# Attention's scores in four quarters of TensorE's array: 64-row keys, 256 query columns, two banks for both groups of heads

## The chip, the cores and the metric

The kernel runs on one core of a Trainium2 chip, in one launch. The metric is the device time of the whole program in microseconds. Three runs of the kernel before took 1055.68, 1055.91 and 1056.14 us; the median is 1055.91 us.

## What is computed

The reference takes x of 2 x 2048 rows of 256 numbers and computes three blocks in a row, each with a residual:

```python
x = x + 0.5 * ffn(layernorm(x))     # router, two of four experts a row, layernorm
x = x + attn(layernorm(x))
x = x + 0.5 * ffn(layernorm(x))     # the same weights again
```

The middle block is a linear attention with 16 heads of 16 dims: Q, K and V are projected, Z is the running sum over rows of the outer products of V and K, and Y is each row's Q times its Z; Y is projected by Wo. There is no softmax. The expert block sends each row to its two best experts of four.

## The kernel before

**Stages.** The program has a stage for the weights and the routing of the first expert block, the first expert block (`mixture(0)`), attention, and the second expert block (`mixture(1)`). Each engine has its own list of instructions in program order, and semaphores connect them. Attention runs from about 405 to 705 us of the span.

**Tiles of attention.** The 4096 rows are 32 tiles of 128 rows (NT = 32), the first 16 of batch 0. Four tiles make a block (TB = 4, eight blocks), for which queries, keys and values are projected together. Each engine's `attention()` has a loop over the tile c; I call one turn a pass, and t = c % 4 its place in the block. A tile is worked as two halves of 64 rows (CH = 64): the running sum (`state`, `zst`) serves the rows before the half, and within the half a 64 x 64 block of scores with a causal mask serves the rest. The 16 heads are two groups m of 8 (KC = 2, HPC = 8), 128 dims each. All operands are split in a high and a low part of 16 bits, and `split_product` makes a product of three matmuls (high x high, high x low, low x high; lines 2040 to 2042).

**The scores.** `scores(c, m)` (line 2083) multiplies the keys of one half, 128 dims x 64 rows, with the queries of that half, expanded to 8 heads x 64 rows = 512 columns. The expanded queries `qx` are zero outside of a head's own 16 dims. SP writes them by eight DMAs a tile (`expand`, line 529), after VectorE's `query_low`. The two halves go to the lower and the upper 64 partitions of the bank m, so that group 0 has bank 0 and group 1 has bank 1. Before it writes, `scores(c, m)` waits until the mask of the tile before has read bank m (line 2089).

**What reads them.** VectorE's `mask_scores(c, m)` (line 1358) multiplies the bank with the mask `causal` and writes `sm`; ScalarE's `score_high` (line 1704) makes the high part, GpSimd's `score_low` (line 754) the low part, and TensorE's `outputs(c)` uses both. `mask_scores(c, m)` is at its place in VectorE's list among many other things: the layernorm of rows for the second expert block, the sums of the first one's last rows, and the splitting of the next block's queries, keys and values.

**The order on TensorE** (line 2158). In pass c: `scores(c+1, 0)`, `y_T(c-1)`, `scores(c+1, 1)`, `project(c-1)`, `keys_values(c, 1)`, then `outputs(c)` and `keys_values(c+1, 0)`, with the next block's work at places set by t: `projected(n+1, 1)` at the end of t = 0, `projected(n+1, 0)` before outputs in t = 1, `keys_T` before and `values` after outputs in t = 2, `rows_out_T` at the end of t = 3. `y_T` turns the output of the tile before, ScalarE's `yT_copy` (line 1720) brings it to SBUF, and `project` (line 2147) multiplies it with Wo; from c = 10 on `project` is preceded by routers of the second expert block's rows.

**The other lists.** ScalarE: `yT_copy(c-1)` stands first in pass c, behind `query_high` at the end of t = 1 and `key_high` at the end of t = 0. VectorE: `mask_scores(c+1, 0)` stands first, behind `query_low` at the end of t = 1; then `update_x(c-1)` once project is done, `mask_scores(c+1, 1)`, `state(c+1, 0)`; `value_low` follows in t = 3, and the first `keys_values` of a block waits for it. GpSimd scatters the second expert block's rows in the passes 20 to 30, and the second block's first load waits for the last scatter.

Of the kernel before, what the change touches and what calls it, by code (L numbers as in the profile page):

```python
# [5 lines left out]
ALU = mybir.AluOpType  # L6
# [3 lines left out]
F16 = mybir.dt.float16  # L10
# [4 lines left out]
P = 128  # L15
# [5 lines left out]
S_SHIFT = 2.0 ** -19  # L21
# [9 lines left out]
def macaron_kernel(nc, x, Wq, bq, Wk, bk, Wv, bv, Wo, bo, router_w, rn_g, rn_b, w1, ln_g, ln_b, w2, on_g, on_b, out):  # L31
    NB, T, D = x.shape
    E, _, H = w1.shape
    NT = NB * T // P
    KC = D // P
# [5 lines left out]
    HPC = P // HD  # L41
    CH = P // 2
# [20 lines left out]
    with ExitStack() as ctx:  # L63
        def sb(name, shape, dt=F32):
            return ctx.enter_context(nc.sbuf_tensor(name, shape, dt))
# [5 lines left out]
        bank = [banks[:, i] for i in range(8)]  # L71
# [121 lines left out]
        bqk = sb("bqk", [P, 2, KC])  # L193
        bvB = sb("bvB", [P, D])
        boB = sb("boB", [P, D])
        causal = sb("causal", [P, CH])
        sameh = sb("sameh", [P, P])


# [115 lines left out]
        def wait(eng, s, value):  # L315
            if value > 0:
                eng.wait_ge(s, value)
# [69 lines left out]
        def logit_bank(O):  # L387
            if O // GO == 2:
                return bank[5][:, D + 48 * (O % 2):2 * D]
            return bank[7] if O % 2 == 0 else bank[6]  # L390


        def last_part(t):
# [167 lines left out]
        def _(pool):  # L561
# [28 lines left out]
            pool.memset(causal[:, :], 1.0)  # L590
            step(pool.memset(sameh[:, :], 1.0))
            for r in range(2):
                rows = slice(r * CH, (r + 1) * CH)
                step(pool.affine_select(out=causal[rows, :], in_=causal[rows, :], compare_op=ALU.is_ge, fill=0.0,
                                        base=0, pattern=[[1, CH]], channel_multiplier=-1))
            sameh_v = sameh[:, :].rearrange("p (j d) -> p j d", d=HD)
            for base, jd, cm in ((0, -HD, 1), (HD - 1, HD, -1)):
                step(pool.affine_select(out=sameh_v, in_=sameh_v, compare_op=ALU.is_ge, fill=0.0,
# [193 lines left out]
        def _(dve):  # L792
# [565 lines left out]
            def mask_scores(c, m):  # L1358
                wait(dve, a_s, KC * c + (m + 1))
                wait(dve, a_sl, KC * (c - 1) + (m + 1))  # L1360
                dve.scalar_tensor_tensor(out=sm[:, m], in0=bank[m][:, :].rearrange("p (j t) -> p j t", t=CH),  # L1361
                                         scalar=S_SHIFT, in1=causal[:, :].unsqueeze(1).to_broadcast([P, HPC, CH]),
                                         op0=ALU.mult, op1=ALU.mult).then_inc(a_sm, 1)

            def update_x(c):
# [5 lines left out]
            def state(c, half):  # L1371
                wait(dve, a_y, c - 1)
                wait(dve, a_dz, 2 * c + half)
                if half == 0 and c % GT == 0:
                    dve.memset(zst[:, c % 2, 0], 0.0).then_inc(a_z, 1)
                    return
                dve.scalar_tensor_tensor(out=zst[:, c % 2, half], in0=bank[2][:, 0:D].rearrange("p (c v) -> p c v", c=KC),
                                         scalar=S_SHIFT, in1=sameh[:, :].unsqueeze(1).to_broadcast([P, KC, P]),
                                         op0=ALU.mult, op1=ALU.mult).then_inc(a_z, 1)

            def attention():
                ktok_low(0)
                values(0)
                value_low(0)
                state(0, 0)
                state(0, 1)
                for m in range(KC):
                    mask_scores(0, m)
                for c in range(NT):
                    n, t = c // TB, c % TB  # L1390
                    more, next_block = c + 1 < NT, n + 1 < NBLK
                    if more:
                        mask_scores(c + 1, 0)
                    if t == 0 and next_block:
                        hT_low(n + 1)
                    if c > 0:
                        wait(dve, a_wo, c)
                        if octet_in(c, 0) is not None:
                            logits(octet_in(c, 0))
                        if octet_in(c, 2) is not None:  # L1400
                            place(octet_in(c, 2))
                        update_x(c - 1)
                    if more:
                        mask_scores(c + 1, 1)
                        state(c + 1, 0)
                    if t == 2 and next_block:
                        ktok_low(n + 1)
                    if t == 3 and next_block:
                        value_low(n + 1)
                    if t == 0 and n + 2 < NBLK:  # L1410
                        x_stats(n + 2)
                    if leaving(c - 3) is not None:
                        token_out(leaving(c - 3))
                    if leaving(c - 1) is not None:
                        token_sum(leaving(c - 1))
                    if quad_in(c - 2) is not None:
                        quad_factors(quad_in(c - 2))
                    for i in rows_taken(c - 1):
                        row_low(i)
                    if quad_in(c) is not None:  # L1420
                        quad_norm(quad_in(c))
                    if octet_in(c, 1) is not None:
                        choose(octet_in(c, 1))
                    if c == LOGITS_IN[-1] + 2:
                        tables(2)
                    if c == LOGITS_IN[-1] + 4:
                        positions(2)
                        gates(2)
                    if more:
                        state(c + 1, 1)  # L1430
                    if t == 1 and next_block:
                        query_low(n + 1)
                    if t == 2 and next_block:
                        values(n + 1)
                twice_low(NP)
                variances(NP)
                twice_low(NP + 1)
                std_parts(NP)
                update_x(NT - 1)
# [333 lines left out]
        def _(pe):  # L1773
# [264 lines left out]
            def split_product(o, lhs, rhs, start, stop, **kw):  # L2038
                (lh, ll), (rh, rl) = lhs, rhs
                pe.matmul(o, lh, rh, start=start, stop=False, **kw)  # L2040
                pe.matmul(o, lh, rl, start=False, stop=False, **kw)  # L2041
                return pe.matmul(o, ll, rh, start=False, stop=stop, **kw)  # L2042
# [40 lines left out]
            def scores(c, m):  # L2083
                n, t = c // TB, c % TB
                if m == 0:
                    if t == 0:
                        wait(pe, a_kl, n + 1)
                    wait(pe, a_qx[c % 2], NX * (c // 2 + 1))
                wait(pe, a_sm, KC * (c - 1) + (m + 1))
                for half in range(2):  # L2090
                    rows = slice(half * CH, (half + 1) * CH)
                    cols = slice(t * P + half * CH, t * P + (half + 1) * CH)
                    last = split_product(bank[m][rows, :].rearrange("p (j t) -> p j t", t=CH),
                                         (kp[:, n % 2, m, 0, cols], kp[:, n % 2, m, 1, cols]),
                                         (qx[:, c % 2, :, m, 0, rows], qx[:, c % 2, :, m, 1, rows]),
                                         True, True)
                last.then_inc(a_s, 1)


# [56 lines left out]
                last.then_inc(a_wo, 1)  # L2156

            def attention():
                for m in range(KC):
                    scores(0, m)  # L2160
                keys_values(0, 0)
                rows_out_T(1)
                for c in range(NT):
                    n, t = c // TB, c % TB
                    if c + 1 < NT:
                        scores(c + 1, 0)
                    if c > 0:
                        y_T(c - 1)
                    if c + 1 < NT:
                        scores(c + 1, 1)  # L2170
                    if c > 0:
                        project(c - 1)
                    if c + 1 < NT:
                        keys_values(c, 1)
                    if t == 1 and n + 1 < NBLK:
                        projected(n + 1, 0)
                    if t == 2 and n + 1 < NBLK:
                        keys_T(n + 1)
                    outputs(c)
                    if c + 1 < NT:  # L2180
                        keys_values(c + 1, 0)
                    if t == 0 and n + 1 < NBLK:
                        projected(n + 1, 1)
                    if t == 2 and n + 1 < NBLK:
                        values(n + 1)
                    if t == 3 and n + 2 < NBLK:
                        rows_out_T(n + 2)
                first_e.append(expert(NP))
                grams(NP, first_e[0])
                y_T(NT - 1)  # L2190
                project(NT - 1)
# [32 lines left out]
```

## Time and profile before

| what | value |
|---|---|
| median of three runs | 1055.91 us |
| span of the profiled execution | 1051.4 us |
| TensorE matmuls (PE), busy | 841.4 us, 80% |
| VectorE (DVE), busy | 725.2 us, 69% |
| GpSimd (POOL), busy | 561.5 us, 53% |
| ScalarE (ACT), busy | 502.8 us, 48% |
| attention (405 to 705 us): PE, DVE, POOL, ACT busy | 260.3, 218.0, 211.3, 176.6 of 300 us |
| granted TensorE clock, whole span | 0.922 |
| granted TensorE clock, 405 to 705 us | 0.96 |

The profiled execution's own time is its span; what lies around it isn't in the profile. PE is TensorE's matmul stream, PEld its weight loads. A matmul counts as busy from its start to its modelled end, and the next one starts long before that end, so a busy PE is not a PE at its peak. A granted clock of 1.0 is 2.4 GHz, 0.5 is 1.2 GHz. In rows of the timeline, the number in square brackets is the time that the engine sat idle before the instruction, and behind the arrow stands what ended it. A count as x2 means that so many like instructions are merged in one row: the two halves of a score stand as x2 for each of its three lines.

### The profile page before, as it was taken

The numbers are of one execution on the slowest core, as the hardware profiler recorded it, in microseconds if no ns is written. First come the engines' busy times: TensorE is split into PE (matmuls) and PEld (weight loads), VectorE is DVE, ScalarE is ACT, GpSimd is POOL, SyncE is SP. The second block draws the span as 40 slices with busy tenths as digits, with TensorE's granted clock in tenths as the row PEclk, the third lists the DMA queues.
The fourth block names the chain that finished last, engine by engine and source line by source line (L and its number), as shares of the span: only waits on it lengthen the run. The fifth ranks groups of instructions, "written<-read, shape, count | busy, mean of one in ns | idle before, by whom it ended". The sixth has DMA issues, their size and how long they took to land.

```text
span 1051.4 us, 26787 instructions
## 1 busy us (share of the span) xinstructions
PE 841.4 (80%) x8660; PEld 653.3 (62%) x8660; DVE 725.2 (69%) x2097; ACT 502.8 (48%) x950; POOL 561.5 (53%) x633
## 2 busy tenths in 40 slices
PE   2570499999999997888889889874999999999600
PEld 1460288887888785555546556553888888888500
DVE  5577677678788764589788865844776775777345
ACT  3563156433444563656666565432664333444311
POOL 4256232672456562687786475681326723555374
PEclk9975699999999998999999999986999999999855
DMA  9053574675666611112222112137346656665353
GB/s 315 22 176 109 134 180 100 183 191 160 142 157 161 147 62 39 45 33 55 51 52 52 32 47 53 54 128 186 95 111 179 193 140 164 166 159 152 110 151 110
DMA packets 191147, 126.06 MB, mean 120 GB/s; under 512 B 126374, under 2 KB 180906, under 8 KB 190634
## 3 DMA queue, kind: packets, MB, share of 16 engines
q1 hardware_dynamic: 177746, 89.72, 32.6%
q0 software_dynamic: 12288, 33.57, 10.7%
q8 instruction: 79, 1.29, 0.5%
q10 hardware_dynamic: 984, 1.07, 0.3%
q14 instruction: 50, 0.40, 0.1%
HBM read 50.89 MB, written 47.19 MB: 93 GB/s over the span
## 4 chain that ended last, share of the span: by engine, by line
PE 42%; POOL 16%; issue 14%; DVE 11%; DMA 6%; SPq 6%; ACT 5%; ACTq 0%; DVEq 0%; POOLq 0%
POOL slots_in L620 6%; PE banks L1950 4%; PE banks L1951 4%; PE banks L1952 4%; PE banks L1935 4%; PE banks L1936 4%; PE banks L1937 4%; POOL area L710 3%; PE banks L1911 2%; SPq L535 2%; DMA area<-slots_out,pos 2%; POOL area L757 2%; PE banks L1912 2%; PE banks L2040 2%; SPq L478 2%
## 5 line engine op out<-in xcount | busy, mean ns | idle before, releaser
L628 POOL TENSOR_TENSOR stds<-vare,expo 128x4 f32<-128x4 f32 x76 | 80.3, 1056 | 218.4 <-DVE vare L941 217.9
L1950 PE MATMUL banks<-w2all,area 128*128 x608 | 166.1, 273 | 4.0 <-DVE area L955 4.0
L1935 PE MATMUL banks<-area,w1h 128*128 128x256 f16 x608 | 166.9, 274 | 0.6 <-DVE area L955 0.6
L1936 PE MATMUL banks<-area,w1h 128*128 128x256 f16 x608 | 166.7, 274 | 0.0
L1937 PE MATMUL banks<-area,w1l 128*128 128x256 f16 x608 | 166.6, 274 | 0.0
L1951 PE MATMUL banks<-w2all,area 128*128 x608 | 165.7, 273 | 0.0
L1952 PE MATMUL banks<-w2all,area 128*128 x608 | 165.7, 273 | 0.0
L955 DVE SCALAR_TENSOR_TENSOR area<-banks,area 128x512 f16<-128x512 f32 x152 | 104.4, 687 | 66.0 <-ACT area L1491 65.9
L1491 ACT ACTIVATE area<-banks 128x512 f16<-128x512 f32 x152 | 89.8, 591 | 112.4 <-PE banks L1937 111.0
L620 POOL DMA_INDIRECT slots_in<-area,spos x96 | 101.9, 1061 | 52.6 <-issue 25.9
L757 POOL TENSOR_TENSOR area<-area 128x512 f16<-128x512 f32 x64 | 79.7, 1255 | 83.8 <-ACT area L1707 83.6
L644 POOL DMA_INDIRECT area<-slots_out,pos x96 | 96.3, 1003 | 27.5 <-issue 21.8
L1499 ACT ACTIVATE area<-banks,stds 128x256 f32<-128x256 f32 x152 | 71.1, 468 | 79.2 <-PE banks L1952 79.1
L1911 PE MATMUL banks<-gramh,area 128*128 x304 | 75.7, 285 | 36.8 <-DMA area<-slots_in 30.7
L2040 PE MATMUL banks<-area 64*128 64x32 f16 (+1 forms) x766 | 73.7, 224 | 30.3 <-DMA area<-area 10.2
L2040 PEld LDWEIGHTS banks<-area 64*128 64x128 f16 (+1 forms) x766 | 39.1, 96 | 60.9 <-issue 27.6
L1912 PE MATMUL banks<-graml,area 128*128 x304 | 75.5, 285 | 0.0
L927 DVE SCALAR_TENSOR_TENSOR area<-area 128x512 f32<-128x512 f16 x76 | 51.9, 683 | 33.2 <-DMA area<-slots_in 33.2
L1707 ACT ACTIVATE area<-area 128x512 f16<-128x512 f32 x64 | 40.1, 628 | 70.3 <-DVE area L1361 67.1
L2042 PE MATMUL banks<-area 64*128 64x32 f16 (+1 forms) x766 | 73.5, 220 | 0.0
L2041 PE MATMUL banks<-area 64*128 64x32 f16 (+1 forms) x766 | 72.9, 220 | 0.0
L1950 PEld LDWEIGHTS banks<-w2all,area 128*128 128x128 f16 x608 | 59.3, 97 | 16.7 <-issue 5.0
(279 smaller groups left out, 2203.9 us busy)
## 6 DMA issues: line engine op xcount, KB each, us to landing
area<-slots_in SPq DMA_DIRECT2D x76, 256.0 KB, 3.2
slots_out<-area SPq DMA_DIRECT2D x152, 128.0 KB
X<-in_L_attn_x_dram SPq DMA_DIRECT2D x8, 512.0 KB, 8.1
slots_in<-zrow SPq DMA_DIRECT2D x16, 256.0 KB, 2.5
area<-area SPq DMA_DIRECT2D x256, 16.0 KB
out_dram<-X SPq DMA_DIRECT2D x32, 128.0 KB, 2.6
area<-slots_in SPq DMA_TRANSPOSE x152
area<-in_L_ffn_w_dram SPq DMA_DIRECT2D x4, 512.0 KB, 12.9
```

The costliest lines, as they stand in the source:

```text
L620: pool.indirect_dma_start(slots_in[G % 2], bass.IndirectOffsetOnAxis(spos[:, O % 2, k, j:j + 1], 0), rows_of(i).rearrange("p c d -> p (c d ...
L757: pool.tensor_tensor(shl[:, c % 2, 1, m], sm[:, m], shl[:, c % 2, 0, m], ALU.subtract).then_inc(a_sl, 1)
L955: dve.scalar_tensor_tensor(out=Rl[:, p % 2, ms].rearrange("p m t -> p (m t)"), in0=bank[k][:, :], scalar=0.0, in1=Rh[:, p % 2, ms].rearran ...
L1911: pe.matmul(o, a[:, c], gramh[c][:, bass.ds(e, 1), :], start=(c == 0), stop=False)
L1912: last = pe.matmul(o, a[:, c], graml[c][:, bass.ds(e, 1), :], start=False, stop=(c == KC - 1))
L1935: pe.matmul(o, w1h[c][m][:, bass.ds(e, 1), :], a[:, c], start=(c == 0), stop=False)
L1936: pe.matmul(o, w1h[c][m][:, bass.ds(e, 1), :], a[:, KC + c], start=False, stop=False)
L1937: last = pe.matmul(o, w1l[c][m][:, bass.ds(e, 1), :], a[:, c], start=False, stop=(c == KC - 1))
L1950: pe.matmul(o, Rh[:, p % 2, k, rows], w2h[k][:, bass.ds(e, 1), :], start=(k == 0), stop=False)
L1951: pe.matmul(o, Rh[:, p % 2, k, rows], w2l[k][:, bass.ds(e, 1), :], start=False, stop=False)
L1952: last = pe.matmul(o, Rl[:, p % 2, k, rows], w2h[k][:, bass.ds(e, 1), :], start=False, stop=(k == HC - 1))
L2040: pe.matmul(o, lh, rh, start=start, stop=False, **kw)
```

## The change

The scores of one group m are computed in four quarters of the array. A quarter takes 64 of the 128 dims (r = 0, 1: four heads each) and one half of the tile's rows, so that its queries are 4 heads x 64 rows = 256 columns; the columns of `qx` that are zero for these dims are no longer multiplied. The quarters with r = 0 write to bank 0 and those with r = 1 to bank 1, in the first 256 columns of each, for both groups m. So both groups use the same two half banks, `scores(c, m)` waits for the mask that came last (`KC * c + m`), and on TensorE `scores(c+1, 1)` moves from its place before `project` to behind `keys_values(c, 1)`. `mask_scores` reads both half banks in one instruction, against a mask that is now 256 columns wide and of 16 bits. In the start, `scores(0, 1)` and the second mask move in the same way.

```diff
-        causal = sb("causal", [P, CH])
+        causal = sb("causal", [P, D], F16)
...
+        def score_part(r):
+            return bank[r][:, 0:D].rearrange("p (j t) -> p j t", t=CH)
...
-                rows = slice(r * CH, (r + 1) * CH)
-                step(pool.affine_select(out=causal[rows, :], in_=causal[rows, :], compare_op=ALU.is_ge, fill=0.0,
-                                        base=0, pattern=[[1, CH]], channel_multiplier=-1))
+                later = causal[r * CH:(r + 1) * CH, :].rearrange("p (j t) -> p j t", t=CH)
+                step(pool.affine_select(out=later, in_=later, compare_op=ALU.is_ge, fill=0.0,
+                                        base=0, pattern=[[0, HPC // 2], [1, CH]], channel_multiplier=-1))
...
             def mask_scores(c, m):
...
-                dve.scalar_tensor_tensor(out=sm[:, m], in0=bank[m][:, :].rearrange("p (j t) -> p j t", t=CH),
-                                         scalar=S_SHIFT, in1=causal[:, :].unsqueeze(1).to_broadcast([P, HPC, CH]),
+                dve.scalar_tensor_tensor(out=sm[:, m].rearrange("p (r j) t -> p r (j t)", r=2),
+                                         in0=banks[:, 0:2, 0:D], scalar=S_SHIFT,
+                                         in1=causal[:, :].unsqueeze(1).to_broadcast([P, 2, D]),
...
+                mask_scores(0, 0)
                 state(0, 1)
-                for m in range(KC):
-                    mask_scores(0, m)
+                mask_scores(0, 1)
...
             def scores(c, m):
...
-                wait(pe, a_sm, KC * (c - 1) + (m + 1))
-                for half in range(2):
-                    rows = slice(half * CH, (half + 1) * CH)
-                    cols = slice(t * P + half * CH, t * P + (half + 1) * CH)
-                    last = split_product(bank[m][rows, :].rearrange("p (j t) -> p j t", t=CH),
-                                         (kp[:, n % 2, m, 0, cols], kp[:, n % 2, m, 1, cols]),
-                                         (qx[:, c % 2, :, m, 0, rows], qx[:, c % 2, :, m, 1, rows]),
-                                         True, True)
+                wait(pe, a_sm, KC * c + m)
+                for key_part, query_part in ((0, 0), (0, 1), (1, 0)):
+                    for half in range(2):
+                        rows = slice(half * CH, (half + 1) * CH)
+                        cols = slice(t * P + half * CH, t * P + (half + 1) * CH)
+                        for r in range(2):
+                            dims = slice(r * CH, (r + 1) * CH)
+                            heads = slice(r * HPC // 2, (r + 1) * HPC // 2)
+                            last = pe.matmul(score_part(r)[rows], kp[dims, n % 2, m, key_part, cols],
+                                             qx[dims, c % 2, heads, m, query_part, rows],
+                                             start=(key_part == query_part), stop=(key_part == 1),
+                                             skip_group_check=True)
...
             def attention():
-                for m in range(KC):
-                    scores(0, m)
+                scores(0, 0)
                 keys_values(0, 0)
+                scores(0, 1)
                 rows_out_T(1)
...
-                    if c + 1 < NT:
-                        scores(c + 1, 1)
                     if c > 0:
                         project(c - 1)
                     if c + 1 < NT:
                         keys_values(c, 1)
+                        scores(c + 1, 1)
```

## Rows read from the trace of the kernel before

**Rows 1.** The page, its first line.

```profile
span 1051.4 us, 26787 instructions
```

**Rows 2.** Waits, 405 to 705 us: who waited for whom, us, times, longest.

```profile
PE banks L2040 <- DMA area<-area: 10.2, 8, 3.7
...
PE banks L2040 <- DVE area L1356: 9.0, 7, 2.7
PEld banks L2155 <- ACT area L1723: 9.0, 13, 1.2
```

**Rows 3.** Timeline of PE, c = 24: start us, us, engine, line, operation.

```profile
645.19 0.41 PE L2040 MATMUL banks<-area 128*64 128x512 f16 x2
...
645.65 0.39 PE L2042 MATMUL banks<-area 128*64 128x512 f16 x2
645.97 0.44 PE L2144 MATMUL banks<-identf,area 128*128 128x128 f32 x2
646.34 0.41 PE L2040 MATMUL banks<-area 128*64 128x512 f16 x2
...
647.11 0.18 PE L1834 MATMUL banks<-routw,area 128*128 128x4 f16 x1
...
648.32 0.23 PE L2040 MATMUL banks<-area 64*128 64x128 f16 x1
...
648.75 0.49 PE L2108 MATMUL banks<-area 128*128 128x128 f32 x2
```

**Rows 4.** Timeline of PE, c = 30: first and last of 24 output pairs.

```profile
699.81 0.20 PE L2040 MATMUL banks<-area 64*128 64x32 f16 x2
...
700.40 0.18 PE L2042 MATMUL banks<-area 64*128 64x32 f16 x2
```

**Rows 5.** Timeline, c = 31, the last pass: y_T and project.

```profile
701.78 0.44 PE L2144 MATMUL banks<-identf,area 128*128 128x128 f32 x2 [0.86 <-ACT area L1717]
...
702.70 1.54 PE L2155 MATMUL banks<-woT,area 128*128 128x256 f32 x4 [0.47 <-ACT area L1723]
```

**Rows 6.** Timeline, c = 1 (t = 1): key_high, yT_copy, project.

```profile
421.64 1.06 ACT L1693 ACTIVATE area<-area 128x1024 f16<-128x1024 f32 x1
...
422.60 0.36 ACT L1723 ACTIVATE area<-banks 128x256 f32<-128x256 f32 x1
...
423.02 1.13 PE L2155 MATMUL banks<-woT,area 128*128 128x256 f32 x4 [0.31 <-ACT area L1723]
```

**Rows 7.** Timeline, c = 6 (t = 2): project, keys_T, the first mask.

```profile
469.59 1.13 PE L2155 MATMUL banks<-woT,area 128*128 128x256 f32 x4 [0.77 <-ACT area L1723]
...
471.12 1.07 PE L2066 MATMUL banks<-ident,area 128*128 128x128 f16 x16
471.74 0.68 DVE L1361 SCALAR_TENSOR_TENSOR area<-banks,causal 128x512 f32<-128x512 f32 x1
```

**Rows 8.** Timeline of PE, c = 11 (t = 3): S0 starts.

```profile
517.61 0.41 PE L2040 MATMUL banks<-area 128*64 128x512 f16 x2 [1.90 <-issue]
```

**Rows 9.** Windows: busy us (count) by engine, granted clock, DMA share, GB/s.

```profile
607.70:611.10 3.40, 3.40 (x19) 1.03 (x17) 1.26 (x2) 2.31 (x6) 0.52 (x1) 0.50 0.24 51
```

**Rows 10.** Timeline of PE: keys_values at c = 9 and 19, then c = 20.

```profile
499.47 0.23 PE L2040 MATMUL banks<-area 64*128 64x128 f16 x1 [1.43 <-DVE area L1377]
...
606.11 0.23 PE L2040 MATMUL banks<-area 64*128 64x128 f16 x1 [2.72 <-DVE area L1356]
...
607.56 0.55 PE L2040 MATMUL banks<-area 128*64 128x512 f16 x2
...
612.61 0.38 PE L2108 MATMUL banks<-area 128*128 128x128 f32 x1
```

**Rows 11.** Timeline, end of attention: the last score_high, score_low, scatter.

```profile
699.50 0.63 ACT L1707 ACTIVATE area<-area 128x512 f16<-128x512 f32 x1 [1.91 <-DVE area L1361]
...
701.55 2.28 POOL L757 TENSOR_TENSOR area<-area 128x512 f16<-128x512 f32 x2
...
707.81 0.96 POOL L620 DMA_INDIRECT slots_in<-w2all,spos  x1 [0.30 <-issue]
```

## The prediction

> **What bounds the kernel now.** I began with the page's span [rows 1]: 1051.4 us in the profiled execution, 4.5 us under the median of the three runs, 1055.91 us. I take those 4.5 us as time around the span that the change doesn't touch, sum against the span, and add the result to the median. The change touches attention alone, 405 to 705 us, 32 passes of its loop with some 9.4 us each. There I read the waits [rows 2] and then TensorE's timeline pass by pass. No engine is full: TensorE waits for DMAs (10.2 us), for VectorE's value_low (9.0 us) and, in its weight loads, for ScalarE's copy of the turned y (9.0 us). So a pass is a ring of engines that hand work on, and what an edit is worth depends on where in the pass TensorE is late. I name passes by t = c % 4, and in pass c call scores(c+1, 0) S0 and scores(c+1, 1) S1.
>
> **Step 1, a shorter score.** In an undisturbed pass S0 starts at 645.19, its third step at 645.65, and the next work at 645.97 [rows 3]: 0.78 us, of which three steps of two column halves take 0.24 + 0.22 + 0.22 and 0.10 is left over to the next work. After the change there are three steps of four quarters with 256 columns. If the quarters stream side by side as the two column halves do, the steps halve to 0.34; with the 0.10 and 0.03 for two more starts a step I take 0.48 us, 0.30 less. No row shows four quarters. The near rows are the outputs' matmuls, whose two row halves write two banks: 24 pairs of 32 columns start in 0.59 us from first to last [rows 4], 0.026 a pair, while one such matmul alone needs 0.22 x 32/512 = 0.014. That fits side by side only just (two in turn would need 0.028). The bounds are 0.44 (side by side, no cost of more starts) and 0.81 (row halves in turn); I take 0.48, nearer the column halves. The Trainium skill, TensorEngine Tiling (Array Packing), Key Properties, has a rule that speaks against a part of the gain: a change of tiling mode drains the engine. The 0.10 in [rows 3] agrees with it, and it is why I leave it whole; without it S would be 0.38.
>
> **Step 2, S1 leaves its place between y_T and project.** Before, S1 ran while ScalarE copied the turned y: y_T at 645.97, S1 at 646.34, project's group at 647.11, 1.14 after y_T [rows 3]. In the last pass no score stands between, and project starts 0.92 after y_T (701.78 to 702.70) [rows 5]. So where ScalarE is free project comes 0.22 sooner, but S1 now stands on TensorE's path behind keys_values(c, 1), with 0.48. For t = 0 and t = 3 that makes -0.30 - 0.22 + 0.48 = -0.04 a pass, 15 passes: -0.6 us. In t = 3 the pass ends on value_low, which VectorE runs after mask_scores(c+1, 1); that mask waits for S1 and comes as late as before, so nothing is won there either.
>
> **Step 3, t = 1.** Here project does not wait for S1 but for ScalarE, whose key_high (421.64, 1.06 us) stands before the copy (422.60); TensorE sat idle 0.31 us and project began at 423.02 [rows 6]. A shorter S0 and no S1 make this wait longer, not project earlier. S1 then comes on top: 0.48 in seven passes (c = 1 to 25), and in four of them (c = 5, 9, 13, 17) VectorE's first mask is 0.16 late for the new wait: 3.4 + 0.6 = 4.0 us. Behind S1 on TensorE's queue stand projected(n+1, 0) and outputs, and for them the ring waits.
>
> **Step 4, t = 2, and the new wait.** Both masks now read the same two banks, so S1 must wait for mask_scores(c+1, 0). In t = 2 this mask stands on VectorE behind query_low: at c = 6 it runs from 471.74 to 472.42, while TensorE had been free for S1 since 471.12 [rows 7]: 1.36 us of wait. Read the same way the other passes give 0.59 (c = 2), 0.30 (c = 10) and none. Project is again bound by ScalarE (0.77 idle [rows 7]). So 7 x 0.48 + 2.25 = 5.6 us; keys_T, outputs and values are queued behind. Part falls into a wait that is there anyway: S0 of t = 3 waits for the DMAs that expand the queries, in order 1.60, 0.53, 1.90 (the largest [rows 8]), 0, 0.66, 0.34 and 0 us (most of the 10.2 us in [rows 2] is such waits); those DMAs hang on query_low and don't move with S1. Left are about 1.6 us. Four waits of S0 for expand in other passes (0.8 to 1.2 us) take back some of step 3, I estimate 1.0.
>
> **Step 5, stretches at half clock.** In c = 20 the granted clock was 0.50 [rows 9], 1.2 GHz, and S0 to outputs took 612.61 - 607.56 = 5.05 us [rows 10] against 648.75 - 645.19 = 3.56 in the like pass [rows 3]. At half the clock a score costs nearly twice as much, and its halving gives nearly twice as much: by the sum of step 2 -0.8 for c = 16 and c = 20, -0.4 for c = 11 and c = 28, -1.0 for c = 0: -3.4 us.
>
> **Step 6, the end.** Towards the end GpSimd works without a wait: its last score_low pair begins at 701.55, although the copy it reads was done at 700.13, and the last scatter at 707.81 lets the second mixture begin [rows 11]. What the passes c = 28 to 30 gain or lose (some +1 us) stays inside this slack of up to 1.4 us, so I count nothing for them.
>
> **Step 7, more half clock.** The waits of steps 3 and 4 get longer: at t = 1 0.31 + 0.78 + 0.30 = 1.4 us, at t = 2 0.77 + 0.78 = 1.5 and, where routers stand before project, about 2.2. Between 417 and 703 us TensorE had seven single waits of 1.35 us or more; four were followed by a stretch at 1.2 GHz (the longest 2.72 us, at 606.11), three were not (as 1.43 us at 499.47) [rows 10]. Fourteen more such waits would at this share bring eight stretches, one of them where one is already. Each costs 1.49 us less the part of the scores, about 1.0, and some of it falls into the DMA waits: 0.85. That is 7 x 0.85 = 6.0 us; the bounds are 0 and 14 x 0.85 = 12.
>
> Nothing for the rest: mask_scores keeps 512 elements a partition, at 0.68 us [rows 7], with an operand of half the bytes; a few hundredths of a us either way would mostly fall into VectorE's slack. The larger causal mask costs GpSimd a few tenths of a us in the start, before it waits for its first input. The first scores, now with keys_values(0, 0) and a mask between, end well before the wait for expand(1).
>
> **Sum:** -0.6 + 4.0 + 1.6 - 1.0 - 3.4 + 6.0 = +6.6 us: 1058.0 in the span's terms, 1062.5 against the median.
>
> **Rivals.** (a) No more half clock than before: the first five terms alone, +0.6, 1056.5. For it: three of seven long waits passed without a fall; against: fourteen new ones. (b) The row halves take turns: S stays 0.81. For it: [rows 4] are near 0.028 a pair; against: they lie 0.002 under it, and 23 spaces in 0.59 us leave no room for turns. Then t = 0 and 3 cost 15 x 0.59 = 8.9, t = 1 7 x 0.81 + 0.6 = 6.3, t = 2 7.9 less about 5 in the DMA waits, and there is less idle time, say three half-clock stretches: some +20, 1076. (c) Faster: S1's new place is hidden where I let it be seen. The place is t = 1: if what ends pass t = 2 isn't the chain through projected(n+1, 0) but the expand DMAs or VectorE in every block, steps 3 and 4 fall to nothing and -0.6 - 1.0 - 3.4 = -5.0 is left, 1050.9. It decides if project at t = 2 keeps its time while S1 at t = 1 moves 0.48; against it stands that ScalarE's query_high waits for projected(n+1, 0), with no slack in the rows read.
> The Trainium skill, TensorEngine Tiling (Array Packing), PSUM Bottleneck, warns that tiling speeds up TensorE but not the copy out of PSUM, which may become the bound. Here that would be masks and scores taking turns on the two banks, (0.48 + 0.68) x 2 = 2.3 us of a pass of 9.4 us: not a bound by itself, but step 4's wait is of this kind.
>
> **How the numbers follow.** About 0.2%, 2.1 us, is what a measurement of this kernel can tell from no change. The forecast with three to twelve stretches (+3 to +12 us) has 0.65, (a) 0.17, (b) 0.07, (c) 0.11. That makes slower 0.72, same 0.17, faster 0.11. The range 1053.5 to 1070.5 leaves out (b), the lower part of (c) and the most half clock; the likeliest case's own range is 1058 to 1068.
>
> **What would show it.** Right: quarters of 256 columns in steps of 0.11 us; project 0.9 us after y_T at t = 0 and 3, unchanged at t = 1 and 2; S1 at t = 2 idle on VectorE's mask; more than six stretches at 0.5 of the clock between 409 and 707 us; GpSimd's last scatter some 6 us later, and a second mixture of the same length. Wrong: steps of 0.22 us (b), a clock as before (a), or projected(n+1, 0) moving without outputs and query_high moving (c).

## The result and the profile after

The changed kernel took 1075.81 us (median of four runs, 1072.84 to 1082.93), the kernel before beside it 1056.03 us: a ratio of 1.0179, 95% interval 1.014 to 1.0218. The forecast was 1062.5 us with a range to 1070.5: the sign was right, but instead of 6.6 us the change costs about 20. The profiled execution took 1072.84 us. Its page, first the span, then TensorE's busy time, then the granted clock in 40 slices:

```profile
span 1071.1 us, 27555 instructions
...
PE 848.2 (79%) x9044; PEld 670.2 (63%) x9044; DVE 726.2 (68%) x2097; ACT 505.8 (47%) x950; POOL 561.2 (52%) x633
...
PEclk9975699999999997989877888986999999999955
```

The span is 19.7 us above that of before [rows 1]. Only 1.7 us lie around it (1072.84 - 1071.1), so of the 4.5 us that I had put there for the kernel before, most was spread between runs. Of the 19.7 us, 19.0 are in attention: from the first score (405.83) to the last scatter it takes 321.6 us, and before 302.6 (405.17 to the scatter at 707.81 in [rows 11]); the other 0.7 us lie ahead of it. What follows the last scatter is some 343.6 us in both. One run below, of 1070.25 us in the changed kernel with fill at t = 1 and 2, was in a slow state, over 1.5% above the fastest of its kernel, and stands in no figure. GpSimd's last scatter, timeline of the kernel after:

```profile
727.43 0.96 POOL L624 DMA_INDIRECT slots_in<-w2all,spos  x1 [0.30 <-issue]
```

An undisturbed pass, c = 3, timeline of TensorE: S0, y_T, project, S1, outputs. It answers [rows 3].

```profile
443.07 0.52 PE L2102 MATMUL banks<-area 64*64 64x256 f16 x12
443.52 0.44 PE L2153 MATMUL banks<-identf,area 128*128 128x128 f32 x2
444.43 1.13 PE L2164 MATMUL banks<-woT,area 128*128 128x256 f32 x4 [0.47 <-ACT area L1728]
...
445.93 0.52 PE L2102 MATMUL banks<-area 64*64 64x256 f16 x12
446.38 0.49 PE L2117 MATMUL banks<-area 128*128 128x128 f32 x2
```

S takes 0.45 us (443.07 to 443.52) instead of 0.78, and project follows y_T by 0.91. Both were forecast (0.48 and 0.92).

Then the waits of TensorE in attention (405 to 727 us): engine, line, what it waited for, us in total, times, longest. They answer [rows 2].

```profile
PE banks L1839 <- ACT area L1728: 17.0, 14, 2.5
PE banks L2164 <- ACT area L1728: 13.1, 15, 1.6
PE banks L2045 <- DVE area L1360: 7.7, 7, 2.0
PE banks L2102 <- DMA area<-area: 7.2, 5, 2.4
```

The two first are the wait for ScalarE's copy of the turned y, ahead of project (L2164) or of the routers before it (L1839). They are 30.1 us together. In the kernel before, where S1 stood in this gap, the same two waits (405.17 to 707.81 us) were 8.3 us:

```profile
PE banks L1834 <- ACT area L1723: 4.9, 6, 1.5
PE banks L2155 <- ACT area L1723: 3.4, 7, 0.8
```

Two passes of the same timeline, c = 1 and c = 2, each S0, y_T, project; the first answers [rows 6]:

```profile
422.24 0.52 PE L2102 MATMUL banks<-area 64*64 64x256 f16 x12
422.69 0.44 PE L2153 MATMUL banks<-identf,area 128*128 128x128 f32 x2
424.54 0.48 PE L2164 MATMUL banks<-woT,area 128*128 128x256 f32 x1 [1.40 <-ACT area L1728]
...
431.11 0.52 PE L2102 MATMUL banks<-area 64*64 64x256 f16 x12
431.90 0.44 PE L2153 MATMUL banks<-identf,area 128*128 128x128 f32 x2 [0.27 <-ACT area L1722]
433.88 1.91 PE L2164 MATMUL banks<-woT,area 128*128 128x256 f32 x4 [1.54 <-ACT area L1728]
```

The waits are 1.40 and 1.54 us, as step 7 had worked them out (1.4 and 1.5). Project of c = 2 takes 1.91 us where that of c = 3 took 1.13: the clock fell just behind its start. Windows of the kernel after: busy us (count) of PE, PEld, DVE, ACT, POOL, then the granted clock, DMA share, GB/s.

```profile
405.83:727.43 321.60, 267.27 (x3708) 184.51 (x3710) 218.12 (x477) 177.81 (x308) 212.44 (x237) 0.85 0.20 50
...
434.10:437.50 3.40, 3.40 (x25) 1.97 (x25) 2.33 (x6) 0.63 (x1) 0.83 (x1) 0.50 0.13 35
471.60:478.40 6.80, 6.37 (x43) 4.93 (x44) 4.96 (x12) 2.55 (x4) 5.69 (x7) 0.50 0.20 54
...
621.80:632.00 10.20, 9.72 (x109) 6.24 (x108) 6.81 (x14) 4.85 (x10) 4.66 (x4) 0.50 0.14 28
```

The clock of attention is 0.85, against 0.95 before. The reader is to see two things: where the clock is 0.50 it stays so for 3.4, 6.8 or 10.2 us (once, at the start, for 13.7), where [rows 9] show one of 3.4 us; and TensorE is busy nearly all of that time (9.72 of 10.20 us). Followed through attention, the clock is at half for 95.4 us in 14 stretches; before it was 27.3 us in 7, of which 6 were of 3.4 us.

### The profile page after: what moved, and what is told of

Same layout as the page of the kernel before. It is cut to its first block, busy times and chain, and to the rows that moved or that the text cites. A ratio compares the mean times of both kernels' runs of the same rounds, so it can differ in the third digit from the quotient of the medians.

```text
span 1071.1 us, 27555 instructions
## 1 busy us (share of the span) xinstructions
PE 848.2 (79%) x9044; PEld 670.2 (63%) x9044; DVE 726.2 (68%) x2097; ACT 505.8 (47%) x950; POOL 561.2 (52%) x633
## 4 chain that ended last, share of the span: by engine, by line
PE 48%; DVE 13%; POOL 12%; issue 11%; ACT 5%; SPq 5%; DMA 4%; ACTq 0%; DVEq 0%; POOLq 0%
POOL slots_in L624 5%; PE banks L1955 5%; PE banks L1940 4%; PE banks L1941 4%; PE banks L1942 4%; PE banks L1957 4%; PE banks L1956 4%; POOL area L714 3%; PE banks L1916 2%; SPq L539 2%; PE banks L2045 2%; PE banks L2164 2%; PE banks L1917 2%; PE banks L2046 2%; PE banks L2047 2%
## 5 line engine op out<-in xcount | busy, mean ns | idle before, releaser
L940 DVE CUSTOM_DVE_ANT_0 area<-banks,area 128x256 f16<-128x256 f32 x152 | 58.3, 421 | 17.3 <-PE banks L1917 16.3
L1940 PEld LDWEIGHTS banks<-area,w1h 128*128 x608 | 60.0, 99 | 7.9
L1941 PEld LDWEIGHTS banks<-area,w1h 128*128 x608 | 59.9, 98 | 7.4
L1365 DVE SCALAR_TENSOR_TENSOR area<-banks,causal 128x512 f32<-128x512 f32 x64 | 43.9, 686 | 30.3 <-PE banks L2102 30.3
```

What stands on the lines that cost most here:

```text
L1940: pe.matmul(o, w1h[c][m][:, bass.ds(e, 1), :], a[:, c], start=(c == 0), stop=False)
L1941: pe.matmul(o, w1h[c][m][:, bass.ds(e, 1), :], a[:, KC + c], start=False, stop=False)
```

## Experiments

Two theories. **A**: the time is lost in the half clock that the longer waits bring; the waits themselves and the new order cost little. **B**: it is lost in the new order and the new wait, which make the ring of engines slower at any clock. In every run attention is taken from the first score to the last scatter of the profiled execution, as above; what follows it is 342.7 to 345.0 us in all of them, and the first score stands at 405.1 to 412.2 us. Attention of one profile is good to a few us only, as runs of one kernel spread (the kernel before in 28 runs from 1050.2 to 1064.4), so ratios to the kernel before, measured beside each run, and their intervals stand with it. The kernel before had medians of 1056.9 to 1058.6 us there.

| run | ratio to before, 95% | attention, us | at half clock, us (stretches) |
|---|---|---|---|
| before | 1 | 302.6 | 27.3 (7) |
| after | 1.0179 (1.014 to 1.0218) | 321.6 | 95.4 (14) |
| order alone | 1.0204 (1.0125 to 1.0283) | 324.0 | 58.0 (12) |
| order and wait | 1.0224 (1.0168 to 1.028) | 331.8 | 75.1 (14) |
| quarters, old place | 1.0442 (1.0375 to 1.0509) | 353.8 | 116.1 (20) |
| before, with fill | 1.0001 (0.9969 to 1.0032) | 301.3 | 10.2 (2) |
| order alone, with fill | 1.0037 (1.0009 to 1.0064) | 310.0 | 17.1 (3) |
| order and wait, with fill | 1.0033 (1.0007 to 1.0059) | 310.6 | 17.1 (2) |
| after, with fill | 0.9991 (0.9965 to 1.0017) | 299.1 | 10.9 (2) |
| after, fill at t = 1 and 2 | 1.0043 (0.9994 to 1.0093) | 306.4 | 27.5 (5) |
| after, more fill | 0.9997 (0.9966 to 1.0028) | 299.9 | 3.4 (1) |
| before, more fill | 0.9961 (0.9931 to 0.9992) | 298.5 | 3.4 (1) |

### The order alone

```diff
 # kernel before
                     if c > 0:
                         y_T(c - 1)
-                    if c + 1 < NT:
-                        scores(c + 1, 1)
                     if c > 0:
                         project(c - 1)
                     if c + 1 < NT:
                         keys_values(c, 1)
+                        scores(c + 1, 1)
```

> Column halves and one bank for each group of heads as before; only scores(c+1, 1) moves behind keys_values(c, 1). Theory A (the half clock): of the 19.7 us of the changed kernel only 3 to 5 are the new order and the new wait, the rest is TensorE's clock, which stood at half for 85 us of attention instead of 24. Here S1 stands on the path with 0.78 instead of 0.45 us, some 0.56 x 15 for t = 0 and 3 and 0.78 x 7 twice for t = 1 and 2 less what the DMA waits take: +14 to +18 us, and TensorE streams longer than in the changed kernel, so less than 50 us at half clock: 1070 to 1078 us. Theory B (the ring: S1 behind project and its wait cost the 19.7 us directly, the half clock falls into waits): S1 costs 0.33 us more here in each of 31 passes, so about 1084 us, with the clock making no difference.

Measured: 1078.7 us (1072.8 to 1085.2), 324.0 us of attention, 58.0 us at half clock. TensorE's timeline of this run, c = 3, first and last line of S1 and outputs: S is 0.77 as before.

```profile
444.84 0.41 PE L2040 MATMUL banks<-area 128*64 128x512 f16 x2
...
445.30 0.39 PE L2042 MATMUL banks<-area 128*64 128x512 f16 x2
445.61 1.16 PE L2108 MATMUL banks<-area 128*128 128x128 f32 x8
```

The place of S1 is enough for the whole loss; neither the quarters nor the new wait are needed for it. It brings most of the stretches as well. Time and half clock are a little above what A had named (1070 to 1078 us, less than 50 us) and the time is under B's 1084, so this run alone doesn't tell A from B.

### The order and the new wait

The same, with `wait(pe, a_sm, KC * c + m)` in `scores`, and the first scores and masks in the new order.

> As the run with the order alone, plus the changed kernel's wait: scores(c+1, 1) waits for mask_scores(c+1, 0) and scores(c+1, 0) for mask_scores(c, 1), though each group still has its own bank. Theory A: the wait costs 2 to 3 us in t = 2 and 0.6 in t = 1, of which the DMA waits take about half, so +1 to +2 us against the order alone, and the quarters then account for the rest against the changed kernel. Theory B: the wait is the larger part, +4 us or more against the order alone.

Measured: 1083.18 us (1081.2 to 1085.1), 331.8 us of attention, 75.1 at half clock. Against the order alone that is 7.8 us more of attention in the profiles, but some 4.5 by the medians and 2 by the ratios, whose intervals overlap. So what the wait costs here isn't known; the profile has 17 us more at half clock.

### The changed kernel with filled waits

Matmuls that nobody reads stand in the waits: on ready operands, into columns of a bank that nothing else uses then. They add work to TensorE's list and take none away.

```diff
 # kernel after
+            def fill(k, b):
+                for _ in range(k):
+                    pe.matmul(bank[b][:, D:2 * D], ident16[:, :], wTh[:, 0, 0, :], start=True, stop=True,
+                              skip_group_check=True)
...
                     if c > 0:
+                        fill((4, 10, 10, 4)[t], 3)
                         project(c - 1)
...
                     outputs(c)
+                    if t == 3 and c + 1 < NT:
+                        wait(pe, a_sm, KC * (c + 2))
+                        fill(6, 0)
```

> The changed kernel with matmuls added whose result nobody reads: 4 (t = 0, 3) or 10 (t = 1, 2) of 256 columns between y_T and project, where TensorE waits for ScalarE anyway (0.5 to 1.6 us), and 6 before the first keys_values of a block, where it waits for value_low. Theory A: the time at half clock in attention falls from 85 us to under 40 and the time to 1059 to 1065 us. Theory B: the added work can only cost: 1075 us or more.

Measured: 1057.61 us (1054.4 to 1061.9, ten runs), 0.9991 of before: the whole loss is gone, more of it than A had forecast (1059 to 1065). Timeline of TensorE in this run, c = 2, S0 to project (L2169 is the fill):

```profile
436.30 0.52 PE L2102 MATMUL banks<-area 64*64 64x256 f16 x12
437.09 0.44 PE L2153 MATMUL banks<-identf,area 128*128 128x128 f32 x2 [0.27 <-ACT area L1722]
437.36 1.25 PE L2169 MATMUL banks<-wTh,ident 128*128 128x256 f16 x10
439.07 0.48 PE L2164 MATMUL banks<-woT,area 128*128 128x256 f32 x1 [0.45 <-ACT area L1728]
```

Project starts 2.77 us after S0 (436.30 to 439.07), just as without fill (431.11 to 433.88). The wait for the copy is still there and just as long; only TensorE isn't idle in it. In 29 of the 31 passes what follows the wait stands as far behind y_T as without fill, or nearer. Windows of this run, columns as above; the second holds the wait of c = 6:

```profile
412.18:711.26 299.08, 264.19 (x4004) 188.55 (x4004) 218.33 (x477) 178.41 (x310) 213.36 (x237) 0.98 0.21 54
...
470.00:480.00 10.00, 8.45 (x120) 5.62 (x118) 5.82 (x13) 6.38 (x10) 9.36 (x10) 1.00 0.02 5
```

Attention is 22.5 us shorter with 84.5 us less at half clock: 0.27 us for each us, 0.9 for 3.4 us (step 7 said 0.85 for a stretch); by the ratios it is some 20 us, 0.24 for each. Where the time went shows when the two runs are laid beside each other pass by pass, from one y_T to the next. 14 of the 30 passes had no half clock in either run, and these are together 0.2 us longer with fill than without; the other 16 are 23.0 us shorter. One pass of each kind, c = 5 and c = 18, both ends of the pass: the kernel after, then with fill.

```profile
459.28 0.44 PE L2153 MATMUL banks<-identf,area 128*128 128x128 f32 x2
470.05 0.44 PE L2153 MATMUL banks<-identf,area 128*128 128x128 f32 x2 [0.27 <-ACT area L1722]
...
600.26 0.44 PE L2153 MATMUL banks<-identf,area 128*128 128x128 f32 x2 [0.67 <-ACT area L1722]
613.52 0.44 PE L2153 MATMUL banks<-identf,area 128*128 128x128 f32 x2
```

```profile
464.40 0.44 PE L2153 MATMUL banks<-identf,area 128*128 128x128 f32 x2
475.18 0.44 PE L2153 MATMUL banks<-identf,area 128*128 128x128 f32 x2 [0.27 <-ACT area L1722]
...
593.16 0.44 PE L2153 MATMUL banks<-identf,area 128*128 128x128 f32 x2
603.79 0.44 PE L2153 MATMUL banks<-identf,area 128*128 128x128 f32 x2
```

c = 5 takes 10.77 and 10.78 us, c = 18, with 6.8 us at half clock in the kernel after, 13.26 and 10.63. Theory B alone falls: order, wait and banks are those of the change, and together they cost nothing that can be measured once the clock stays up.

### Fill at t = 1 and 2 alone

The same without the fill of t = 0, of t = 3 and behind outputs: `(0, 10, 10, 0)`.

> The changed kernel with the added matmuls only in the passes t = 1 and t = 2 (10 each between y_T and project), none at t = 0 and 3. If the waits of t = 1 and 2 make the clock fall, as the prediction had it, the time at half clock falls from 95 us to 35 to 45 us (the start and the falls at t = 0 and 3 stay), attention from 321.6 to 304 to 309 us, the ratio to before to 1.003 to 1.007. If waits matter alike wherever they stand, 60 us or more stay at half clock and the ratio stays over 1.010.

Measured: 1059.29 us (1053.5 to 1065.2, six runs); in the profiled execution, 1056.8 us and so one of the shorter, attention 306.4 us, as expected, and half clock 27.5 us, less than the 35 to 45 expected. No stretch is left at a wait of t = 2, two of 3.4 us at t = 1, and one of the long ones at the end of a t = 3. So fill in 16 of the 31 passes, at the waits that steps 3 and 4 named, took away 68 of the 84.5 us, two of the three long stretches at t = 3 among them, though nothing was filled there.

### The quarters with S1 in its old place

The changed kernel with `scores(c + 1, 1)` again between y_T and project.

> The changed kernel with scores(c+1, 1) back in its old place between y_T and project, with the new wait for mask_scores(c+1, 0) there. Theory A: at t = 2 project now waits for the late mask (2 to 3 us later), at t = 1 in the four passes with a late mask too, S1 is out of the path otherwise: +10 to +15 us of ring, and no less half clock than in the changed kernel: 1076 to 1084 us. Theory B: S1 is hidden behind the copy of the turned y again, most of the 19.7 us goes: 1064 us or less.

Measured: 1107.1 us (1100.8 to 1108.5), attention 353.8, half clock 116.1 us. It is much dearer than I had expected. Waits of TensorE in attention, and its timeline in one pass (S0, y_T, S1, project):

```profile
PE banks L2102 <- DVE area L1365: 62.4, 30, 4.0
```

```profile
449.10 0.52 PE L2102 MATMUL banks<-area 64*64 64x256 f16 x12
449.55 0.44 PE L2153 MATMUL banks<-identf,area 128*128 128x128 f32 x2
451.50 0.52 PE L2102 MATMUL banks<-area 64*64 64x256 f16 x12 [1.51 <-DVE area L1365]
451.95 0.48 PE L2164 MATMUL banks<-woT,area 128*128 128x256 f32 x1
```

In 30 passes S1 waits for the mask of S0, 2.1 us on the mean, and project with all behind it waits too. With both groups in the same banks, S1 has to move; the move isn't a free choice beside the quarters. Two banks that keep both groups apart and still let the quarters stream side by side weren't tried.

The Trainium skill, TensorEngine Tiling (Array Packing), PSUM Bottleneck, warns that the copy out of PSUM may become the bound when TensorE is tiled. This run agrees in part: with the score at 0.45 us, 62.4 us of TensorE's time hang on the mask that reads it. But the masks take some 0.68 us each, two in a pass of about 11 us; what makes TensorE wait for them is S1 so close behind S0 in the same banks. In the changed kernel itself that wait is 0.3 us in all, as S1 comes later.

### The kernel before with fill

`fill((0, 3, 6, 0)[t], 3)` before project, and 6 behind outputs at t = 3, in the kernel before.

> The kernel before with matmuls added whose result nobody reads: 3 (t = 1) or 6 (t = 2) of 256 columns before project and 6 before the first keys_values of a block. Theory A (the half clock): five of its stretches at half clock go, attention's 302.6 us fall to 297 to 299 and the time by 3 to 6 us; the filled changed kernel, 299.1 us of attention, is then 1 to 3 us longer than this one, which is what order and wait cost by themselves. Theory B (the ring alone): no gain, ratio 1.000 or more.

Measured: 1054.75 us, ratio 1.0001. The half clock goes from 27.3 to 10.2 us, attention only from 302.6 to 301.3. Theory A missed here (3 to 6 us less, attention 297 to 299), and its rival's "no gain" is what came. Pass by pass, the six passes that had more half clock without fill are 3.9 us shorter for 15.6 us of it, 0.25 for each us as after the change; the other 24, which differ by up to 2.4 us either way, gave 1.9 back. So fill by itself gives next to nothing here, and what it gave the changed kernel is no gain that any kernel has from it.

### The order, and the order with the wait, both with fill

The two first experiments, with the fill of the changed kernel (4, 10, 10, 4 and 6).

> The kernel before with S1 alone moved behind project (scores still in two halves with 512 columns), and with the same filling matmuls as the run 'after with fill', whose results nobody reads. Theory A (what the move cost was the half clock in the longer waits; at full clock the moved S1 costs its length on the path where the old place hid it): stretches at half clock in attention 15 us or less, against 58.0 without fill, attention 310 to 316 us (the filled kernel before 301.3), total about 1066 to 1071. Rival (fill undoes every difference whatever stands on the path, as other work hides S1): attention 303 us or less, total within 0.3% of the kernel before. Rival B (the move itself costs through the ring of row halves): attention above 319 us.

> As the run beside it, with the change's new wait of the scores for the mask of the step before as well (all of the change but the quarters, with fill). Theory A: attention 311 to 318 us, 1 to 3 us more than the run beside it, half clock 15 us or less; what is between this and the changed kernel with fill (299.1 us) is then what the quarters give back at full clock, some 10 to 15 us (28 passes at four steps, 0.33 us less per step where S stands on the path would be 37 at most). Rival (the quarters give back nothing on the path): attention 299 to 303 us here too. Rival (the new wait is dear at full clock also): 7 us or more above the run beside it, as without fill (331.8 against 324.0).

Measured: 1063.96 and 1061.32 us, attention 310.0 and 310.6, half clock 17.1 us in both. Windows of the first and of the second:

```profile
407.37:717.39 310.02, 286.43 (x3620) 191.18 (x3620) 217.53 (x477) 177.66 (x310) 212.42 (x237) 0.97 0.20 52
```

```profile
411.66:722.30 310.64, 287.25 (x3620) 190.88 (x3620) 216.75 (x477) 178.14 (x310) 211.60 (x238) 0.97 0.21 52
```

With the fill the change comes apart into its three edits at nearly full clock (the filled kernel before has less fill, as S1 stands in its gap). By attention of the profiles: 301.3, with the order 310.0 (+8.7), with the wait 310.6 (+0.6), with the quarters 299.1 (-11.5). By the ratios of all runs: +0.36%, -0.04%, -0.42%, some +3.8, -0.4 and -4.4 us, each known to about 4 us, so that only the last may stand clear of nothing. The profile of order and wait was the longest of its ten runs (1069.1 us, median 1061.32), so -11.5 may be some us too much. Without fill the same steps are +21.4, +7.8 and -10.2 us of attention. Shown is the sum: at nearly full clock the three edits together cost nothing, and the loss of some 20 us goes with the half clock. That the quarters give back there what S1's move costs is how the profiles read; the ratios allow it and don't settle it. The half clock was 2 us above what I had expected, the first total 2 us under it, the second attention just under its 311.

### More fill in both kernels

More of it: (4, 12, 14, 4) after and (0, 3, 7, 0) before, 7 behind outputs, 3 before the S0 of a block's first tile, 24 before that of tile 1 and, ahead of attention, 14 before the first turned rows.

> The filled changed kernel with more added matmuls: 4, 12, 14, 4 before project by t, 7 before a block's first keys_values, 3 before S0 at t = 3, 24 before the second tile's scores and 14 in the first mixture where TensorE waits some 345 us into the run. Theory A: no half clock in attention and fewer slow starts of it; attention 294 to 298 us, the ratio 0.990 to 0.996. Theory B: 1.000 or more.

> The kernel before with the same additions (0, 3, 7, 0 before project). Theory A: attention 293 to 296 us, ratio 0.988 to 0.994, 1 to 3 us less than the changed kernel with them. Theory B: 1.000 or more.

Measured: after 1055.69 us (1047.6 to 1059.7), before 1052.62 us (1047.7 to 1057.4), each with one stretch of 3.4 us left. Both expectations missed: attention is 299.9 and 298.5 us where at most 298 and 296 were expected, and the ratios are 0.9997 and 0.9961 where 0.990 to 0.996 and 0.988 to 0.994 were. Window of the second:

```profile
407.74:706.23 298.49, 272.96 (x3532) 179.86 (x3532) 219.45 (x477) 177.50 (x310) 214.17 (x237) 0.99 0.22 54
```

The kernel before with more fill is the only version whose interval lies under the kernel before: 0.9961, 0.9931 to 0.9992. At full clock the change is worth nothing that can be told (0.9997 against 0.9961, intervals that overlap), and nothing speaks for keeping it.

## Why the prediction was right in its sign and wrong in its size

**Steps 1 to 3 went as forecast, step 4 in part.** S is 0.45 us (0.48 forecast), with the 0.10 that is left over to the next work. Project follows y_T by 0.91 (0.92), and stands at t = 1 where it stood: S0 + 2.30 in c = 1 (422.24 to 424.54; before 420.72 to 423.02). S1's wait for the mask, in waits of the changed kernel with fill, where clock doesn't blur it:

```profile
PE banks L2102 <- DVE area L1365: 1.9, 3, 0.8
```

Three passes with 1.9 us; step 4 had 2.25 us in three. In the changed kernel itself it is only 0.3 us. Taken pass by pass, step 4's own figures also leave 2.4 us behind the DMA waits and not 1.6, which would put the sum at +7.4. What steps 2 to 4 cost together, +4.0 us by forecast, is near the limit of what can be seen. Where neither the kernel before nor the changed kernel with fill had half clock, 23 passes, the change adds 1.9 us: 0.39 a pass at t = 1 (step 3: 0.48), nothing at t = 2 and a little less than nothing at t = 0 and 3. The totals with fill in both differ by 0.1% with an uncertainty of 0.4%. So these steps aren't what made the forecast miss.

**Step 5, -3.4 us, did not come.** It let the old stretches stand, each a little cheaper. In c = 20, timeline of TensorE after, first score and outputs:

```profile
622.17 0.85 PE L2102 MATMUL banks<-area 64*64 64x256 f16 x12
...
627.82 1.44 PE L2117 MATMUL banks<-area 128*128 128x128 f32 x5
```

5.65 us, against the 5.05 of [rows 10]: the score did get cheaper, but now the clock is at half for the whole pass (from 621.80 on) and not for a part of it. With fill the same pass takes 3.54 us (612.30 to 615.84).

**Step 7 is the step that failed, by its size.** Its waits have the forecast lengths (1.4 to 1.6 us at t = 1, 1.2 to 2.5 at t = 2), and falls of the clock are about as many as forecast: 11 between 416 and 703 us against 5 before, where step 7 had 7 more. They stand at three places. All seven waits of t = 2 brought one (3.4 to 6.8 us long, 37 in sum), of the t = 1 waits only one did (3.4 us, c = 9, with another wait of 1.49 us behind it), and three stand at the end of t = 3, where TensorE waits for value_low as it did before [rows 10]; these last 10.2 us each. One wait of the first and one of the third kind, timeline of TensorE after, c = 10 and c = 19:

```profile
514.99 0.18 PE L1839 MATMUL banks<-routw,area 128*128 128x4 f16 x1 [2.53 <-ACT area L1728]
...
620.57 0.23 PE L2045 MATMUL banks<-area 64*128 64x128 f16 x1 [1.96 <-DVE area L1360]
```

The price held too, 0.9 us for 3.4 us at half clock in the changed kernel. What was wrong is the unit: I priced a fall as one stretch of 3.4 us, because all five of before in that part were that long. The eleven of after last 6.5 us on the mean, and three of the four old places at t = 3 got longer as well, which I had left as they were. Half clock grew by 68.1 us (27.3 to 95.4) where the step had 7 x 3.4 = 24: 54.6 us in the part that the step looked at, 17.1 of them at t = 3, and 13.5 at the start and the end of attention, for which the prediction had no term. At 0.27 us each the 68.1 are 18 us for a term of 6.0, and with it the sum of the prediction would be +18.7 (+22 without step 5); 19.8 was measured. The 0.27 comes from the run that took this loss away, so that nearness is no second proof; it shows which term was short, and by some 12 us. My upper bound for this term, 12, rested on the same unit: it counted waits, and the length of a stretch had no bound in it.

**The rivals.** (a) needs a clock as before, and 0.85 against 0.95 excludes it. (b) gave 1076, nearly the time measured, for a reason that is wrong: the row halves don't take turns, as 0.45 us shows. A rival's number may be met by chance; the row that it named decides. (c) falls by the sign. The 0.39 us a pass at t = 1 with the clock up speak against its reason too, a place of S1 that is hidden.

**What stays open.** Why a stretch lasts longer after the change. TensorE is busy for 6.37 of 6.80 and 9.72 of 10.20 us inside of two of them, and the clock stayed at half. Why fill at t = 1 and t = 2 took away stretches at t = 3 is open too, and so is what the passes without half clock gave back when the kernel before was filled (17.1 us less at half clock gave 1.3 us of attention).

## What to carry to other kernels

When an edit shortens or moves matmuls on an engine whose waits are filled by just these matmuls, price the gap that is left by what the clock does after it, and give the length of a stretch at half clock a bound of its own, not only the number of falls. To tell a dear wait from a dear clock, fill the wait with matmuls that nobody reads: if the work behind still starts at the same distance and the time is gone, it was the clock. An edit that gives two users one buffer forces an order; try that order alone first, since here it already cost all of the loss.

## What the runs showed of the hardware

- In attention the clock fell from 2.4 to 1.2 GHz in 14 stretches, 13 of them beside waits of 1.0 to 2.5 us with dense work around them, and was there for 95.4 of 321.6 us. The Trainium skill, TensorE: Matmul & The Clock Gate, A second HAM failure mode: psum-queue depth-cycling, tells of a kernel in which short idle times between groups of matmuls make the clock go up and down, at a loss of throughput; the trace agrees, with these 14 stretches.
- Work that nobody reads can pay: 262 matmuls (7 x 4 + 8 x 10 + 8 x 10 + 8 x 4 + 7 x 6) made the changed kernel some 20 us faster (ratio to the kernel before 1.0179 without them, 0.9991 with them).
- Four 64 x 64 quarters with 256 columns each stream side by side: 0.45 us for twelve matmuls, with 0.10 of it left over to the next work, against 0.78 for six with 512 columns.
